# A two-layer kernel (selective scan with routed experts, then attention with routed experts): z projection inside the scan loops, step sizes ahead of the variance, softplus sum on VectorE, other orders in the first batch and the routing

**Profile.** One profiled execution on the slowest core, in us unless ns is written; L12 is line 12 of the kernel. 1 busy time (PEld: TensorE's weight loads), 2 busy tenths in 40 slices (PEclk: granted clock), 3 DMA queues, 4 the chain that ended last, 5 costly groups with the idle time before them and its releaser, 6 DMA issues.

```text
span 1784.3 us, 21181 instructions
## 1 busy us (share of the span) xinstructions
PE 1398.0 (78%) x7736; PEld 580.1 (33%) x7736; DVE 1383.9 (78%) x2232; ACT 989.0 (55%) x1237; POOL 730.1 (41%) x433
## 2 busy tenths in 40 slices
PE   3577868857785876367889988898999998999866
PEld 2344444424442435112222223232333332333211
DVE  5799689979969976898888777778776877787711
ACT  3355635556574552002766655667657666667776
POOL 0499458748848822200520226522236423122210
PEclk8699979979997997556999999999999999999988
DMA  7244354224314411300210211321112212111111
GB/s 244 96 147 162 93 167 169 94 80 167 140 49 146 172 59 51 107 1 19 82 46 7 43 31 43 83 42 33 24 26 83 54 20 46 28 40 17 20 54 31
DMA packets 76260, 134.54 MB, mean 75 GB/s; under 512 B 10807, under 2 KB 44599, under 8 KB 76055
## 3 DMA queue, kind: packets, MB, share of 16 engines
q1 hardware_dynamic: 61564, 116.41, 20.7%
q0 software_dynamic: 14592, 16.79, 5.1%
HBM read 107.35 MB, written 32.11 MB: 78 GB/s over the span
## 4 chain that ended last, share of the span: by engine, by line
PE 40%; DVE 31%; issue 14%; ACT 11%; POOL 3%; DMA 1%; SPq 0%; DVEq 0%; POOLq 0%; ACTq 0%
DVE top L1405 11%; PE ps L1909 10%; PE ps L1887 7%; ACT big L925 6%; DVE h_ring L1072 5%; PE ps L1897 4%; PE ps L1958 3%; DVE hc_ring L1079 3%; PE ps L1968 3%; PE ps L1786 2%; PE ps L1646 2%; POOL h_ring L503 2%; DVE places L1385 1%; DVE dt_ L1133 1%; PE ps L1637 1%
## 5 line engine op out<-in xcount | busy, mean ns | idle before, releaser
L1405 DVE TENSOR_REDUCE top<-ps 128x1 f32<-128x512 f32 x1024 | 646.1, 683 | 191.2 <-PE ps L1887 187.9
L925 ACT ACTIVATE big<-ps 128x1024 f32<-128x1024 f32 x512 | 493.9, 1026 | 323.0 <-PE ps L1897 320.9
L503 POOL TENSOR_TENSOR h_ring<-dtx,b_ring 128x1024 f32<-128x1024 f32 x128 | 310.9, 2440 | 83.7 <-DVE hc_ring L1079 53.0
L1887 PE MATMUL ps<-k_op,q_op 48*128 48x512 bf16 x1024 | 280.6, 415 | 79.0 <-DVE top L1405 72.3
L1072 DVE TENSOR_TENSOR_SCAN h_ring<-ps,h_ring 128x1024 f32<-128x1024 f32 x128 | 288.7, 2276 | 7.2 <-ACT ps L706 6.0
L1909 PE MATMUL ps<-big,v_grp 128*32 128x512 f32 x2048 | 289.6, 639 | 4.7 <-ACT o_T L933 4.0
L637 POOL DMA_INDIRECT acc_dram<-y_out,row x64 | 100.8, 1574 | 427.5 <-DVE y_out L1451 387.5
L1897 PE MATMUL ps<-q_op,k_op 51*128 51x512 bf16 x1024 | 206.7, 403 | 52.8 <-ACT big L925 37.9
L706 ACT ACTIVATE ps<-dt_,a_neg 128x1024 f32<-128x1024 f32 x128 | 143.7, 1128 | 132.3 <-DVE h_ring L1072 120.6
L1887 PEld LDWEIGHTS ps<-k_op,q_op 48*128 48x128 bf16 x1024 | 66.1, 94 | 396.0 <-DVE top L1405 324.2
L1646 PE MATMUL ps<-hc_ring,ident 128*128 128x512 f32 x384 | 185.2, 607 | 0.0
(11 more groups left out here) (224 smaller groups left out, 1691.8 us busy)
## 6 DMA issues: line engine op xcount, KB each, us to landing
b_ring<-b_dram SPq DMA_DIRECT2D x128, 512.0 KB, 3.8
q_op<-ops_dram SPq DMA_DIRECT2D x32, 192.0 KB, 3.7
k_op<-ops_dram SPq DMA_DIRECT2D x32, 192.0 KB, 4.7
ops_dram<-qk_parts SPq DMA_DIRECT2D x7, 768.0 KB, 3.6
w<-in_w POOLq DMA_DIRECT2D x16, 256.0 KB, 3.8
ops_dram<-qk_parts SPq DMA_DIRECT2D x7, 512.0 KB, 4.5
x_all<-in_x SPq DMA_DIRECT2D x4, 512.0 KB, 6.3
xn_all<-slots_dram SPq DMA_DIRECT2D x4, 512.0 KB, 6.0
```

Of the source, the lines that this page charges most:

```text
L503: nc.gpsimd.tensor_tensor(h_sb[i], dtx[:, h], b_sb[i], ALU.mult).then_inc(S("bx_ready"), 1)
L925: A(big[r % 2][:, 2 * pair:2 * pair + 2].rearrange("p j c -> p (j c)"), banks(bank, 2), ACT.Exp, scale=HD ** -0.5).then_inc(S("exp_done"), 1)
L1405: V.tensor_reduce(top2[:, c, h * NBLK + k:h * NBLK + k + 1], b_, AX_X, ALU.max).then_inc(S("top_done"), 1)
L1887: M(bank("top_done", n + 1), q_op[r, o, k * P:(k + 1) * P], k_op[r, o, cols[c]], start=True, stop=True).then_inc(S("s_ps"), 1)
```

**Old kernel.**

- time, median of 3 (lowest to highest): 1784.29 us (1783.74 to 1786.39)
- the profiled execution: time, span: 1786.09 us, 1784.3 us
- granted TensorE clock, mean: 0.895
- busy share PE, DVE, ACT, POOL: 78%, 78%, 55%, 41%
- first layer's first table load for a_exp, for silu: 18.69 and 20.22, 1.28 us each
- normalised x of batch 0 turned by: 12.0
- first convolution operation on VectorE: 27.82
- last of the first batch's step sizes: 69.1
- first scan of batch 0, of batch 2: 85.86, 398.77
- last sum of batch 1's loop begins: 350.46
- chain of waits from 330 to 760: VectorE scans 12.4%, VectorE products 8.7%, sums of states 4.6%, z projections 2.4%, gates 2.2%

**Reference program.**

```python
D_MODEL, D_STATE, D_CONV, D_INNER = 128, 16, 4, 256
xn = layernorm(x)
xp, z = split(xn @ W_in.T)                  # 256 channels each
xc = silu(causal_conv(xp, conv_w) + conv_b) # 4 taps
Bp, Cp = split(xc @ W_x.T)                  # 16 states each
dt = softplus(xc @ W_dt.T + b_dt)
A = -exp(A_log)
h_t = exp(dt_t * A) * h_(t-1) + dt_t * B_t * x_t   # 1024 steps, 256 channels x 16 states
y_t = sum_s h_t[s] * C_t[s]
y = layernorm(y) * ln_g + ln_b + xc * D_param
s = (y * silu(z)) @ W_out.T
# router: 8 experts, argmax of softmax(xn @ wg), 512 slots each in order of tokens
g = silu(gate * (expert(xn) ))              # dispatched tokens, each times W[e] plus b[e]
x = x + s * g
# second layer: attention with 16 heads and an expert-choice FFN of 8 experts; output x + s * g
```

**Patch.** The z projections of a batch are put into its loop, at units 23 and 27, in the PSUM banks that the decays use; ScalarE copies z to SBUF there and applies the silu in place after the loop. The next batch's step sizes, and all that they need on TensorE and ScalarE, come ahead of the old batch's variance, scaling and mixing. The correction (1 + u) - 1 is subtracted and u added on VectorE, where GpSimd subtracted u before; the relus move from VectorE to ScalarE. The first tap of the next batch stands ahead of the last product of the loop. PSUM banks 4 and 5 take the means, 6 and 7 the B and C projections. Half of the rows are gathered inside the second batch's loop and the rest right behind it; the gates stand at other places. Ahead of the first loop, convolution comes before the normalisation of the other batches, the projections of the step sizes before the turns, and B, C behind the logits. The table for the exponential of A_log is loaded later.

```diff
@@ -485,11 +483,6 @@
         def _(pool):
             pool.sem_inc(S("bx_ready"), 4)
 
-            def lost_part(b, h):
-
-                pool.wait_ge(S("u1_ready"), 2 * b + h + 1)
-                nc.gpsimd.tensor_tensor(lost[:, h], lost[:, h], u_exp[:, h], ALU.subtract).then_inc(S("lost_ready"), 1)
-
             def state_in(n):
 
                 b, h, i = n // UNITS0, n % UNITS0 // NS, n % 4
...
                 if n % UNITS0 == NS:
                     pool.wait_ge(S("dtx1_ready"), b + 1)
                 nc.gpsimd.tensor_tensor(h_sb[i], dtx[:, h], b_sb[i], ALU.mult).then_inc(S("bx_ready"), 1)
...
 
-                pool.wait_ge(S("dt_ready"), 4 * b + 4)
+                pool.wait_ge(S("dt_step"), 6 * b + 6)
                 nc.gpsimd.tensor_tensor(dtx[:, 1], dt_[:, 1], xc[:, 1], ALU.mult).then_inc(S("dtx1_ready"), 1)
 
...
             scattered = counter()
+            gathered = counter()
             for b in range(B):
-                for h in range(NH2):
-                    lost_part(b, h)
                 for n in range(UNITS0):
                     state_in(b * UNITS0 + n)
                     if n == 9:
                         second_dtx(b)
                     if b == 0 and n >= 3 and n % 3:
                         scatter_in(next(scattered))
+                    if b == 1 and n >= 8 and n % 3:
+                        gather_out(next(gathered))
                     if b == 2 and n in (5, 13):
                         gated_sum(n // 8)
                     if b == 2 and n in (17, 21):
...
@@ -559,11 +552,9 @@
                     for k in range(next(scattered), B * NBLK):
                         scatter_in(k)
                 if b == 1:
-                    gather_out(0)
-                    gather_out(1)
-                if b == 2:
-                    gather_out(2)
-                    gather_out(3)
+                    pool.wait_ge(S("gathered_out"), 16 * 2 * NBLK)
+                    for r in range(next(gathered), B * NBLK):
+                        gather_out(r)
 
...
@@ -718,31 +709,60 @@
-            def softplus(b):
-
-                for h in range(NH2):
-                    act.wait_ge(S("dt_ps"), 2 * b + h + 1)
-                    A(dt_[:, h], banks(2 * h, 2), ACT.Abs, bias=b_dt[:, h:h + 1]).then_inc(S("softplus_step"), 1)
-                for h in range(NH2):
-                    act.wait_ge(S("softplus_step"), 6 * b + h + 1)
-                    if h == 0:
-                        act.wait_ge(S("bx_ready"), UNITS0 * b + 4)
-                    A(u_exp[:, h], dt_[:, h], ACT.Exp, scale=-1.0).then_inc(S("softplus_step"), 1)
-                for h in range(NH2):
-                    act.wait_ge(S("softplus_step"), 6 * b + h + 3)
-                    A(dt_[:, h], u_exp[:, h], ACT.Ln, bias=1.0).then_inc(S("softplus_step"), 1)
+            def dt_abs(b, h):
+
+                act.wait_ge(S("dt_ps"), 2 * b + h + 1)
+                A(dt_[:, h], banks(2 * h, 2), ACT.Abs, bias=b_dt[:, h:h + 1]).then_inc(S("softplus_step"), 1)
+
+            def dt_exp(b, h, step):
+
+                act.wait_ge(S("softplus_step"), 8 * b + step)
+                if h == 0:
+                    act.wait_ge(S("bx_ready"), UNITS0 * b + 4)
+                A(u_exp[:, h], dt_[:, h], ACT.Exp, scale=-1.0).then_inc(S("softplus_step"), 1)
+
+            def dt_log(b, h, step):
+
+                act.wait_ge(S("softplus_step"), 8 * b + step)
+                A(dt_[:, h], u_exp[:, h], ACT.Ln, bias=1.0).then_inc(S("softplus_step"), 1)
+
+            def dt_relu(b, h):
+
+                A(relu[:, h], banks(2 * h, 2), ACT.Relu, bias=b_dt[:, h:h + 1]).then_inc(S("softplus_step"), 1)
+
+            def keep_b_rows(b):
+
+                act.wait_ge(S("bc_ps"), b + 1)
+                if b:
+                    act.wait_ge(S("b_stored"), 16 * b)
+                A(b_rows[:], banks(6, 2, NS), ACT.Copy).then_inc(S("b_rows_ready"), 1)
+
+            def first_parts(b):
+
+                if b:
+                    act.wait_ge(S("c_ps"), UNITS0 * b * 3 // 4)
+                    act.wait_ge(S("c_cols_ps"), b)
+                A(bc[:], banks(6, 2, PARTS), ACT.Copy).then_inc(S("b_rows_ready"), 1)
+
+            def other_parts(b):
+
                 act.wait_ge(S("rest_ready"), b + 1)
                 A(bc[32:64, :], rest[32:64, :], ACT.Copy)
                 A(bc[64:96, :], rest[64:96, :], ACT.Copy).then_inc(S("b_rows_ready"), 1)
 
-            def keep_bc(b):
-
-                act.wait_ge(S("bc_ps"), b + 1)
-                if b:
-                    act.wait_ge(S("b_stored"), 16 * b)
-                    act.wait_ge(S("c_ps"), UNITS0 * b * 3 // 4)
-                A(b_rows[:], banks(4, 2, NS), ACT.Copy).then_inc(S("b_rows_ready"), 1)
-                A(bc[:], banks(4, 2, PARTS), ACT.Copy).then_inc(S("b_rows_ready"), 1)
+            def step_parts(b):
+
+                dt_abs(b, 0)
+                dt_exp(b, 0, 1)
+                dt_abs(b, 1)
+                dt_log(b, 0, 2)
+                dt_exp(b, 1, 3)
...
+                A(zs[:, :, cols[c]], ps[:, 2:4, :], ACT.Copy).then_inc(S("zs_ready"), 1)
+
             def z_silu(b, c):
 
-                act.wait_ge(S("z_ps"), 2 * b + c + 1)
-                A(zs[:, :, cols[c]], ps[:, z_bank(c):z_bank(c) + 2, :], ACT.Silu).then_inc(S("zs_ready"), 1)
+                act.wait_ge(S("zs_ready"), 4 * b + 2)
+                A(zs[:, :, cols[c]], zs[:, :, cols[c]], ACT.Silu).then_inc(S("zs_ready"), 1)
 
             def y_squares(b, c):
...
@@ -824,6 +849,9 @@
             def units(b):
 
                 for n in range(UNITS0):
+                    if n - 2 in Z_AT:
+                        keep_z(b, Z_AT.index(n - 2))
+                        act.wait_ge(S("zs_ready"), 4 * b + Z_AT.index(n - 2) + 1)
                     decay(UNITS0 * b + n)
                     if n == 1:
...
+            last_tap(0, 0)
             act.wait_ge(S("var_ready"), 2)
             A(std[:, NBLK:], mv[:, NBLK:, 1], ACT.Sqrt, bias=eps_col[:]).then_inc(S("std_ready"), 1)
-            A(a_exp[:], a_log[:], ACT.Exp).then_inc(S("a_exp_ready"), 1)
             table(ACT.Silu)
-            keep_xnT0(0)
-            last_tap(0, 0)
             last_tap(0, 1)
             conv_out(0, 0)
             conv_out(0, 1)
-            for b in range(1, B):
-                keep_xnT0(b)
             logs_and_exps()
-            keep_bc(0)
-            softplus(0)
+            A(a_exp[:], a_log[:], ACT.Exp).then_inc(S("a_exp_ready"), 1)
+            dt_abs(0, 0)
+            dt_exp(0, 0, 1)
+            dt_abs(0, 1)
+            keep_xnT0(1)
+            dt_log(0, 0, 2)
+            dt_exp(0, 1, 3)
+            keep_xnT0(2)
+            dt_relu(0, 0)
+            dt_log(0, 1, 5)
+            dt_relu(0, 1)
+            keep_xnT0(3)
             act.wait_ge(S("lg_ready"), 1)
             A(ex[:], lg[:], ACT.Exp).then_inc(S("ex_ready"), 1)
+            keep_b_rows(0)
+            first_parts(0)
+            other_parts(0)
             for b in range(B):
                 units(b)
                 more = b < B - 1
+                gated = {1: (0, 1), 2: (2, 3)}.get(b)
                 if more:
                     last_tap(b + 1, 0)
+                table(ACT.Silu)
+                if gated:
+                    out_gates(gated[0])
+                if more:
                     last_tap(b + 1, 1)
-                table(ACT.Silu)
+                    conv_out(b + 1, 0)
                 keep_second_y(b)
                 if more:
-                    conv_out(b + 1, 0)
+                    conv_out(b + 1, 1)
                 z_silu(b, 0)
                 z_silu(b, 1)
-                if more:
-                    conv_out(b + 1, 1)
+                if gated:
+                    out_gates(gated[1])
+                logs_and_exps()
                 y_squares(b, 0)
                 y_squares(b, 1)
-                if b == 1:
-                    out_gates(0)
-                    out_gates(1)
-                if b == 2:
-                    out_gates(2)
-                    out_gates(3)
-                logs_and_exps()
+                if more:
+                    step_parts(b + 1)
                 y_scale(b)
                 if more:
-                    keep_bc(b + 1)
-                    softplus(b + 1)
                     keep_s(b)
                 if b == 0:
...
@@ -1054,15 +1091,19 @@
                 V.tensor_tensor(result, ex[:], over(r8[:], 2, E), ALU.mult).then_inc(S("probs_ready"), 1)
                 dve.wait_ge(S("probs_ready"), n + 1)
 
+            def add_tap(b, h, j):
+
+                if j == 1:
+                    dve.wait_ge(S("tap_ready"), 2 * b + h + 1)
+                else:
+                    dve.wait_ge(S("conv_done"), 3 * (2 * b + h) + j - 1)
+                V.scalar_tensor_tensor(xc[:, h, j:], banks(2 * h, 2)[:, 0:T - j], tap(j, h), xc[:, h, j:],
+                                       ALU.mult, ALU.add).then_inc(S("conv_done"), 1)
+
             def conv(b, h):
 
```

(179 more changed lines are left out.)

10 lines of the change are left out of this document (5 added, 5 removed).

**Effect.** Change in run time: +0.34%.

The kernel with the change takes 1790.54 us (1788.89 to 1792.03) against 1784.2 us before: ratio 1.0034, 95% interval 1.0023 to 1.0045, so 0.34% slower. The span of its profiled execution is 1787.1 us.

A forecast was written before the change was run, and what follows sets the result against it. VectorE was taken as full in the first layer's loops, so savings lie before the first scan and between batches: 17 + 0 + 3 + 3 + 3.6 - 1 = 25.6 us off 1784.3, giving 1759 us, between 1741 and 1774.

The forecast's parts named there:

- the sum of the gaps: Between batches: 3 us saved at each of two boundaries, none at the first.
- The forecast's own way to slower: First products delayed 6 us per batch, second-loop gathers starve scans by 10, start leaves 5: about 1795 us; slower 0.04.
- GpSimd beside VectorE: Between batches: two 3.1 us subtractions leave GpSimd, but its first state products stretch VectorE's scaling and mixing the same way.
- The first gap: First batch boundary: no gain, since its expert pass waits behind a later mix and out projection.
- The loops: All four first-layer loops: z fits into the slack of two scans, 1 us cost allowed; about 3.2 us a state stays.
- The start: Before the first scan: logits become the path, ending at 53; scan at about 69 instead of 85.86, 17 us saved.
- Behind the last batch: After the last batch only z goes, saving 3.6 us.

**Why the prediction was wrong.**

The forecast was 1759 us, between 1741 and 1774, from 17 us at the start, 3 us at each of two gaps between batches, none at the first, 3.6 behind the last batch and 1 us of cost in the loops. The kernel took 1790.54 us.

**Main cause.** The change puts the next batch's step sizes ahead of the old batch's scaling and mixing. Scaling and mixing then run beside GpSimd's first input terms, which stretch VectorE's operations by 8.4 us, and what follows the mix becomes serial. The stretching as a whole is no larger than before (VectorE's total is 1383.9 us in both kernels), but most of it now lies ahead of the out projection. The mix ends 51.7 us behind the last scan instead of 32.7 (393.1 - 341.4, and 378.4 - 345.7). Behind it come the out projection (6.62 us at a granted clock of 0.55, after TensorE had stood idle for 21.99; before, 5.47 us at 0.69 after 2.61), ScalarE's copy of it (1.02) and, behind that copy in ScalarE's order, the decays that the next scans need. VectorE stands idle for 6.48 us ahead of the third batch's first scan and for 5.83 ahead of the fourth's. The three gaps grow by 5.9, 6.3 and 5.7 us, 17.9 in all, more than the 14.3 us gained at the start. With the old order alone put back, the rest of the change kept, the kernel took 1765.75 us, 24.8 less. With the new order kept and GpSimd's first term of a batch held back until the mix was done, it took 1764.98 us, 25.6 less: either edit breaks the chain. With the terms held back and ScalarE's copy moved behind the first two decays as well, it took 1761.45 us.

**The step that failed: the sum of the gaps.** The forecast gave 3, 3 and 0 us as gain. It followed VectorE's queue to the last operation before the scan, and named the late mix and out projection only as the way to the other side ("delay each batch's first products by 6 us"). It missed in two places. On VectorE's queue nothing was gained: the last operation ahead of the third loop ends 52.9 us behind the last scan, and 53.0 before. And the wait of ScalarE's queue was put at nothing: the copy stood ahead of the first decays in both kernels, but before, it ended at 385.1 while the decays waited for step sizes until 389.9; after, it began at 398.75. With the copy moved behind the first two decays of the last two batches the kernel took 1781.09 us, 9.5 less, and those gaps fell to 52.9 us. What the forecast took for the gain of the gaps is what the change gives without its new order: with the old order put back the gaps were 0.3, 3.2 and 3.9 us shorter than before.

**The forecast's own way to slower.** Its 6 us came out in each gap (5.9, 6.3 and 5.7). Its total of about 1795 us is near the measured 1790.54 by luck: it counts the 6 us once, as 1784.3 - 5 + 6 + 10, where three boundaries give 18 and 1807 us; it put the gathers at 10 us, and the scans of the second loop waited 0.8 for GpSimd; it left 5 us at the start, where 14.3 were gained.

**GpSimd beside VectorE: the mechanism was right, its place in the sum too small.** The forecast said that the first input terms would stretch the scaling and mixing as the old subtractions had stretched the step sizes. They did: four terms ran from 375.98 for 12.30 us, and VectorE's operations on two SBUF operands took 3.25 us in place of 1.23, 6.63 in place of 2.36 for the pair, and 4.81 in place of 2.73 for four short ones. VectorE's total came out the same before and after, 1383.9 us, so taking the subtractions from GpSimd gave VectorE nothing in busy time; one contention was traded for another. With the first term held back until the mix was done, VectorE's total fell by 25.2 us and the three gaps by 25.4: the stretched operations lay on the chain to the out projection one for one. The Trainium skill (SBUF — State Buffer, "SBUF: two separate sides") says that VectorE and GpSimd share a port pair under an exclusive lock, and that of a VectorE operation with two SBUF inputs and a GpSimd operation that reads SBUF the one that starts first keeps the pair for the whole instruction while the other waits. The trace agrees: the two engines took turns, and a VectorE operation of 1.2 us took about 3.3, the 1.2 and most of a term of 2.35, while VectorE's product, which reads PSUM and one SBUF operand, kept its mean of 1.20 us in all kernels.

**The first gap.** No change was forecast, since the expert pass waits behind a later mix. It grew by 5.9 us: the out projection ended and the expert pass began 56.0 us behind the last scan (at 228.1), against 47.9 before (at 232.1); from there to the next scan it took 13.9 us instead of 16.0.

**The loops.** 1 us was allowed for all four, as z was to fit into the slack of two scans; they cost 7.1. A unit took 3.04 to 3.07 us before (the forecast had about 3.2) and 3.08 to 3.14 after. ScalarE's copy of z waits for the z projection and delays a decay, and VectorE waits 0.55 us twice a batch, 4.4 us for all. Waits for GpSimd's terms are 0.9 us longer in the first loop (1.98 against 1.09) and 0.8 in the second, where gathers are issued between the terms. The last 1 us stays open.

**The start.** 14.3 us instead of 17. The order of events was as forecast: convolution first, step sizes beside the turns, logits as the path. The logits also began where the forecast had them, at 43.21 (53 less 9.55 is 43.45). But they took 13.82 us, and the routing began at 57.13. The granted clock was 0.50, the 1.2 GHz level, through all of them; it had fallen while TensorE stood idle between 37.7 and 43.2, and rose again at about 60, in the projections of B and C. In the kernel before, the same matmuls took 9.55 us at a mean of 0.74: the clock was 1.00, the 2.4 GHz level, up to 57.3 and 0.50 from 57.6 on, though TensorE had worked without a pause since 37.66. So the 9.55 us were a length at one course of the clock, and the forecast carried them to another place; why the clock fell in the midst of the train there is open. B reached SBUF only at 69.1, and the first scan waited 2.48 us for GpSimd's term; from the first reduction to that scan it took 14.4 us, where 15.4 were forecast.

**Behind the last batch.** 3.2 us were gained, 3.6 forecast: z's matmuls are off the chain there.

**What to carry to other kernels.**

When work is moved ahead of other work between two loops, follow the work that is moved back to its last consumer on every engine's queue, and not only on the busiest one: a copy that only clears a buffer holds the next loop as soon as it stands ahead of that loop's first instruction and its producer is late. Taking an operation from GpSimd helps VectorE only if GpSimd's other work doesn't move into the same stretch. Where GpSimd's work starts can be worth more than what it computes, as one wait gave 25.6 us here. A new order can be right and still lose until what it collides with is moved: with GpSimd's terms held back and the copy moved behind the first decays, the new order gave the fastest kernel measured, 1761.45 us. The length of a train of small matmuls doesn't carry over to another place in the kernel: look at the granted clock under the old row, and price the train at both levels (9.55 us at a mean of 0.74 and 13.82 at 0.50 here).

**What the runs showed of the hardware.**

- Two SBUF operands on VectorE and a term on GpSimd hold each other up, and both sides lose: the four terms took 12.30 us beside VectorE's operations, and 10.20 us when held back, where only the first ran beside such an operation (3.29 us, the other three 2.34 each).
- Holding the terms back cost nothing as long as the decays were later: the first scans waited for ScalarE. With the decays early too, the scan waited 2.32 us for the first term, at two boundaries.
- Scans, which read the decay from PSUM and one SBUF operand, kept a mean of 2.28 us in all six kernels, with GpSimd running beside them in every loop.
- TensorE's granted clock fell from 1.00 to 0.50 in the midst of 64 back-to-back 128x8 matmuls of the kernel before, between 57.3 and 57.6, with no pause ahead of it.

```profile
376.76 10.20 POOL L497 TENSOR_TENSOR h_ring<-dtx,b_ring 128x1024 f32<-128x1024 f32 x4 [22.93 <-DVE y L1217]
```

That is GpSimd's row of the kernel whose first term waits for the mix; it starts 0.8 us later by the clock of the span than the changed kernel's row at 375.98, but its whole gap starts some 8.5 us earlier (last scan at 332.9 against 341.4).
